# Value tiles of 32 columns for each head instead of 17, in the attention of a post-norm layer with experts

### What does this kernel compute?

```python
B, T, C, H = 2, 2048, 256, 16           # HS = 16; E = 8 experts, DFF = 1024
qkv = x @ W_qkv + b_qkv                 # per head q, k, v of width 16
q, k = rope(q), rope(k)
att = softmax(where(causal, q @ k.T / sqrt(HS), -1e9))
y = (att @ v) @ W_proj + b_proj
x = layernorm(x + y)
x = layernorm(x + experts(x))           # one of 8 experts a token, capacity 640, relu
```

### What does the change do?

Each head's value block becomes 32 columns wide. The tile is filled with ones before, as it was, and 16 columns are overwritten, so that 16 columns of ones stand beside the values; the product now writes all 128 rows of its bank, of which the later stage reads the same 17 in each 32. The bank is no longer cleared once ahead of its first use, and the wait for that goes. The value tile in DRAM and in SBUF grows from 17 to 32 columns a head (v_d, vt, v_s).

```diff
-VW = HS + 1
-OW = P // HPU
+VW = 2 * HS
@@ attention
-        out_cleared = sem("out_cleared")
@@ pv_step
-                if u == 0 and n == 0:
-                    pe.wait_ge(out_cleared, 1)
...
                 for j in range(HPU):
-                    last = nc.tensor.matmul(out_p[j * OW:j * OW + VW, off:CHUNK],
+                    last = nc.tensor.matmul(out_p[j * VW:(j + 1) * VW, off:CHUNK],
                                             v_s[i][:, kb, j * VW:(j + 1) * VW], probs[n % NPROB][:, j, off:CHUNK],
                                             start=(kb == 0), stop=(n == LAST[c]))
@@ attention, VectorE
-            nc.vector.memset(out_p[:], 0.0).then_inc(out_cleared, 1)
@@ third stage, normalise
-                heads = psA[t % 2][:].rearrange("p (h w) -> p h w", w=OW)
+                heads = psA[t % 2][:].rearrange("p (h w) -> p h w", w=VW)
```

### What did one profiled run look like?

How to read it: one execution, slowest core, us unless ns; L and a number is a source line. 1 busy time by engine, 2 the same in 40 slices (tenths; PEclk the granted TensorE clock), 3 DMA queues, 4 the chain that set the end, 5 groups by cost and what they waited for, 6 DMA issues and landing times. The chain is left out here.

```text
span 1406.5 us, 22719 instructions
## 1 busy us (share of the span) xinstructions
PE 1261.7 (90%) x7857; PEld 634.4 (45%) x7857; DVE 1131.7 (80%) x2682; ACT 776.1 (55%) x1098; POOL 276.0 (20%) x382
## 2 busy tenths in 40 slices
PE   8892997999999999999999999999477649999997
PEld 4550132333333333333333333332366539999996
DVE  6994986989999898898998999990367628888886
ACT  3441065676667676666767666668255435445442
POOL 1336001111111201201111111112233311111121
PEclk9995598999999999999999999999788759999999
DMA  6675185131131121121211310000556322343330
GB/s 198 212 212 150 41 154 136 31 77 32 31 77 32 35 73 32 53 56 31 73 36 32 84 24 17 16 9 9 166 164 205 121 85 94 119 142 102 97 106 21
DMA packets 120272, 119.04 MB, mean 85 GB/s; under 512 B 32988, under 2 KB 106847, under 8 KB 120160
## 3 DMA queue, kind: packets, MB, share of 16 engines
q1 hardware_dynamic: 116576, 109.14, 27.8%
q0 software_dynamic: 3584, 8.47, 1.7%
HBM read 79.08 MB, written 44.45 MB: 88 GB/s over the span
## 5 line engine op out<-in xcount | busy, mean ns | idle before, releaser
L630 ACT ACTIVATE probs<-scores 128x1024 f32<-128x1024 f32 (+3 forms) x640 | 539.3, 895 | 322.3 <-PE scores L521 322.0
L686 DVE TENSOR_REDUCE part_max<-ring 128x1 f32<-128x512 f32 x768 | 478.1, 684 | 23.1 <-PE ring L553 22.2
L553 PE MATMUL ring<-k_stack,q_stack 96*128 96x512 bf16 (+3 forms) x1280 | 403.4, 364 | 31.3 <-DMA k_stack<-pieces_d 24.5
L521 PE MATMUL scores<-q_stack,k_stack 99*128 99x512 bf16 (+3 forms) x1280 | 341.0, 351 | 15.8 <-DMA q_stack<-max_rows 11.7
L539 PE MATMUL out_p<-probs,v_s 128*17 128x512 f32 (+3 forms) x2560 | 296.2, 535 | 0.5 <-POOL probs L738 0.3
L553 PEld LDWEIGHTS ring<-k_stack,q_stack 96*128 96x128 bf16 x1280 | 114.4, 98 | 335.8 <-DVE part_max L686 150.3
L680 DVE CUSTOM_DVE_ANT_0 scratch<-ring,mask_s 128x384 f32<-128x384 f32 (+2 forms) x384 | 196.6, 554 | 37.8 <-issue 35.6
L521 PEld LDWEIGHTS scores<-q_stack,k_stack 99*128 99x128 bf16 x1280 | 113.2, 98 | 190.1 <-issue 63.1
L738 POOL TENSOR_SCALAR_AFFINE_SELECT probs<-probs 128x512 f32<-128x512 f32 x128 | 81.5, 637 | 397.0 <-ACT probs L630 381.0
L1414 PE MATMUL psY<-w_hi,h_hi 128*128 128x256 f32 x320 | 90.9, 284 | 0.0
L1416 PE MATMUL psY<-w_hi,h_lo 128*128 128x256 f32 x320 | 89.8, 281 | 0.0
(11 more groups left out here) (115 smaller groups left out, 1415.3 us busy)
## 6 DMA issues: line engine op xcount, KB each, us to landing
w_whole<-w SPq DMA_DIRECT2D x16, 1024.0 KB, 6.6
q_stack<-pieces_d SPq DMA_DIRECT2D x192, 64.0 KB, 2.9
k_stack<-pieces_d SPq DMA_DIRECT2D x192, 64.0 KB, 3.0
o_d<-o_s SPq DMA_DIRECT2D x32, 256.0 KB, 2.2
p_o<-o_d SPq DMA_DIRECT2D x8, 1024.0 KB, 6.1
slots_d<-no_row SPq DMA_DIRECT2D x1, 5200.0 KB, 28.0
xe<-slots_d SPq DMA_DIRECT2D x8, 650.0 KB
v_d<-vt SPq DMA_DIRECT2D x8, 544.0 KB, 3.4
```

The lines of the kernel that those rows point to most:

```text
L521: last = nc.tensor.matmul(scores[p][:, hh, off:CHUNK], k_stack[i][0:KROWS, kb // TPC, j, kb % TPC * P:(kb % TPC + 1) * P], q_stack[i][0:KR ...
L553: last = nc.tensor.matmul(slot[:, h * w:(h + 1) * w], q_stack[i][0:SROWS, qt // TPC, j + h, qt % TPC * P:(qt % TPC + 1) * P], k_stack[i][0 ...
L630: nc.scalar.activation(probs[n % NPROB][:, 2 * p:2 * p + 2, off:CHUNK], scores[p][:, :, off:CHUNK], ACT.Exp, scale=SCALE).then_inc(exp_don ...
L686: nc.vector.tensor_reduce(part_max[:, qt, j, t:t + 1], ring[m % 3][:, 0:w], axis=AX.X, op=ALU.max).then_inc(ring_read, 1)
```

### What were the times without the change?

| | |
|---|---|
| median of 3 runs | 1408.48 us (1407.0 to 1413.79) |
| profiled execution, its own time | 1408.48 us |
| its span | 1406.5 us |
| TensorE busy | 1261.7 us (90%) |
| VectorE busy | 1131.7 us (80%) |
| ScalarE busy | 776.1 us (55%) |
| mean granted clock | 0.939 |

### Faster or slower?

Slower: a run takes 0.57% more time than it did.

The kernel with the change takes 1417.19 us in the median of 9 executions (1413.98 to 1424.64) beside 1411.05 us (1407.0 to 1413.79) for the one before. The ratio is 1.0057, 95% interval 1.0042 to 1.0073: slower, by about 8 us as a ratio and 6 us between the medians. The profiled execution has a span of 1414.0 us.

What follows compares the result with a forecast made beforehand. TensorE and VectorE together were taken to bound attention, where the change mainly acts. All terms were 0 us except 1.5 us for the stores, so +1.5 us on 1408.5; predicted 1410 us, range 1403 to 1419.

Steps and rivals of the forecast that it cites:

- The direction: Whole kernel: the terms sum to +1.5 us on 1408.5 us, a little slower.
- no difference as the likeliest case: Whole kernel: the time stays the same, chance 0.78, against 0.08 for faster and 0.14 for slower.
- the weight loads at 0 us: Attention's value products: loads of 32 columns cost the same as those of 17 (96 ns) and hide, 0 us.
- The four heads do run side by side: Attention's value products: four heads already run together, so filling strips changes neither columns streamed nor matmul count, 0 us.
- The rival for slower: Attention: wider loads or outputs add 0.1 us to each of 320 value steps, 1440 us; slower had chance 0.14.
- The rival for faster: Attention: a value step's 0.13 us beyond its 512 columns shrinks with full groups, 1390 us; faster had chance 0.08.
- The end of the first stage: Last stores of v: 480 KB more at 200 GB/s take 2.4 us, of which 1.5 us show.
- the value loads hidden: Attention's value loads: issued a head group or more ahead, they stay hidden even doubled from 4.7 us.

### Why was the prediction wrong?

**The direction was right, the size wrong.** The forecast was 1.5 us more, and no difference as the likeliest case. Measured were 6 us between medians and 8 us by the ratio (0.42 to 0.73% slower). Two causes of like size were found. The fp32 weight load grew from 96 to 109 ns on an engine that is full, 3 to 4 us in all and the largest single item in the traces; with the product alone wide the kernel was 0.17% slower. The doubled traffic costs 2 to 3 us at two exposed places; with the value tile alone wide the kernel was 0.28% slower. The intervals of these two times overlap.

**The step that failed: the weight loads at 0 us.** The prediction said that a load of 32 columns should cost what one of 17 does, and that the loads hide. The first half was read off two rows: 96 ns for 17 fp32 columns and 98 ns for 128 bf16 columns, as if loads had a floor near 96 ns. But the types differ. The profile of the kernel before had an fp32 row for it, in the expert stage:

```profile
L1414 PEld LDWEIGHTS psY<-w_hi,h_hi 128*128 128x128 f32 x320 | 60.9, 190 | 0.0
```

Among fp32 loads alone, 17 columns take 96 ns, 24 take 102, 32 take 109 and 128 take 190: about 0.85 ns a column on top of some 81 ns. By the Trainium skill, page TensorE: Matmul & The Clock Gate, section LDWEIGHTS (loading the stationary operand), a load takes P / 1.2 ns for P columns, 0.83 ns for each; the slope here agrees, the fixed part comes on top. The Trainium skill says on the same page, section Weight-path perf modes — Fast Weight Load (FWL) and DoubleRow, that the fast load is on for 128 weights that are not fp32, which fits 98 ns for bf16 beside 190 ns for fp32.

Nor does it hide wholly. Of a step's eight loads, one load's growth shows. The last four matmuls of a step of 512 columns start 441 ns after the first with 17 columns, 447 ns with 24 and 453 ns with 32, and from there to the next matmul it is 544 or 545 ns whatever the width. So the load ahead of the first four is exposed and the load ahead of the last four hides. That makes 12 to 13 ns in each of the 320 steps, 4 us of TensorE's work. A head group of 40 steps took 101.33 us before, 101.61 with 24 columns and 101.82 to 101.86 with 32, and with the tile wide but the product narrow 101.37. With the product alone wide, the five undisturbed groups grew by 0.22 to 0.49 us, 3 us over all eight, so most of the 4 us reaches the time. TensorE is busy for 99% of such a group and VectorE for 91%. With both parts wide the four undisturbed groups grew by 0.21 to 0.74 us, two of them by 0.3 us more than with the product alone; that excess stays open.

**What was right about the product.** The four heads do run side by side, and filling their strips does not lengthen the streaming: eight matmuls of 512 columns went from 1.05 to 1.06 us, with the growth also there at 128 columns (0.41 to 0.43). The rival for slower (0.1 us a step, 1440 us) had the right place, and was about eight times too large, 0.1 for 0.013 us. The rival for faster, that full strips shrink the fixed part of a step, went the wrong way: the fixed part grew. The prediction gave that part as 0.13 us. This is the time from a step's first value matmul to the matmul behind the step, 985 ns, less 512 columns at 1.67 ns; the row that it names, 1.05 us, gives 0.20 us.

**The end of the first stage: right, and nearly the size.** 1.5 us were forecast for the larger last store of v. VectorE's pause between its last work there and its first in attention was 7.8 us in the traces with the narrow store (7.80, 7.84, 7.79) and 8.9 to 9.1 us in those with the wide one, also with the store alone wide (8.91): 1.1 to 1.3 us.

**A missed place: the first maxima.** The prediction called the value loads hidden, because the first is issued 37 us ahead of its use. For their own data this is so: with the tile alone wide, a later head group kept its length. But the second value load stands in the same queue ahead of the first rows of maxima, and TensorE waits for those at about 228 us. That wait was 6.0 to 7.3 us in the four traces with narrow loads (mean 6.8) and 7.9 to 9.4 us in the three with wide loads in this place (mean 8.7), so 1.9 us more; the longest of the four and the shortest of the three are 0.5 us apart. The last of these maxima lands 0.5 us after a fill of 5200 KB in every trace, and from its issue that fill took 27.1 us in the mean with narrow loads and 28.2 with wide ones, 1.1 us more. So this place costs 1 to 2 us. When the wide load was issued behind the maxima, the wait was 4.6 us, and the whole kernel was 0.2% slower than before (0.04 to 0.36%) instead of 0.45 to 0.57%. Part of that gain is the clock: over the 20 us from 220 us the granted clock was 0.91 in the mean, and 0.74 in the kernel before. No run moved the narrow load, so how much of the gain belongs to the width is not shown.

**The sum.** 3 to 4 us for the weight loads, 1.1 for the stores, 1 to 2 for the wait: 5 to 7 us, against 6 to 8 measured. The parts alone agree: with the product wide alone 0.17% (0 to 0.33%), with the tile wide alone 0.28% (0.13 to 0.43%), together 0.45%; the whole change gave 0.57 and 0.45%. The sum leaves out the short waits below. In the two traces of the whole change attention ended 9.3 and 12.3 us later than in the one of the kernel before, so these traces do not prove the sum complete.

**What stays open.** A wait of 1.5 to 1.8 us for maxima near 905 us stood in all three traces with both parts wide and in none of the other five, where it was below 0.6 us. Its head group took 0.6 to 2.5 us more than an undisturbed one of the same kernel, and no run isolated it. A similar one near 600 us also came where neither traffic nor order in attention had changed, so it does not need the change. The last two stages took 412.5 to 419.6 us over all traces and say nothing on the change.

### What carries over to other kernels?

Padding the stationary operand to a full strip of 32 columns bought nothing here, where the heads ran side by side already, and its load costs by the column: compare it with loads of the same type only, and multiply by the steps of an engine that is full. Before calling a larger prefetch hidden, look at what stands behind it in its queue, not only at who uses its data. Where a stage's length varies by more than the effect, as the first stage's did, a pause between two fixed instructions can still show it.

### What did the runs show of the hardware?

A short wait of TensorE can cost more than itself, where the granted clock falls behind it. In the kernel after, TensorE stood still before the matmul at 600.10 us, and in the window behind it the granted clock was 0.72 on average, between the two levels of 2.4 and 1.2 GHz. A value product of 256 columns took 1.08 us there, and 0.63 us in the kernel before at the same place:

```profile
600.00:606.00 6.00, 5.90 (x31) 1.94 (x31) 3.75 (x8) 3.59 (x4) 0.00 (x0) 0.72 0.55 130
...
601.79 1.08 PE L535 MATMUL out_p<-probs,v_s 128*32 128x256 f32 x8
```

The wait was 1.9 us longer than at this place before, and the head group 3.4 us longer. The clock does not fall each time. At the same place TensorE waited 2.20 us with only the store wide and 2.21 us with only the product wide. In the 6 us behind, the granted clock was 0.72 in the first case and 1.00 in the second:

```profile
594.00:600.00 6.00, 5.65 (x27) 1.70 (x31) 3.51 (x8) 3.08 (x4) 0.00 (x0) 0.72 0.49 132
```

```profile
595.00:601.00 6.00, 5.65 (x37) 2.21 (x38) 4.69 (x10) 4.54 (x6) 0.00 (x0) 1.00 0.48 132
```

The head groups took 104.83 and 103.39 us, for 101.83 before. What decides between the two was not tested.
